# A hybrid network on one core: feed-forward weights folded by butterflies, and experts in an unrolled loop of alternating gathers and scatters

## The edit

In `mlp_weights` the sums and differences between 128-row tiles move from TensorE's accumulation to VectorE: for the down weights three butterfly stages of an addition and a subtraction over all eight tiles, for up and gate one addition and one subtraction for each of four column quarters. TensorE then makes one product for each output tile, 12 in all and 512 columns wide, into four buffers in place of two. The down weights are loaded first, the two large loads and the small ones go out from two engines' queues, and each consumer waits for its own load.

In `experts` the loop is written out for all 64 experts, the indices are read in place from `slot_token` in place of copies, the routing weight is read in place from the gathered rows, and the small GpSimd operation (`carry_on_pool`) ahead of each block of gathers and each scatter is gone. GpSimd issues one gather and one scatter in alternation, the scatter five experts behind the gather. At the end the two sums come back in four pieces each, and each piece is added when both its parts are there. The core of the diff:

```diff
--- before.py
+++ after.py
@@ -737,59 +737,99 @@
...
-        raw_dn = sb("raw_dn", [P, KI, D], F32)
+        sum_ug = sb("sum_ug", [P, KD, 2 * INTER], F32)
+        raw_dn = [sb(f"raw_dn{i}", [P, KI, D], F32) for i in range(2)]
...
+        jobs = [(w_dn[:, 2 * n:2 * n + 2, :].rearrange("p c n -> p (c n)"), [(c, D) for c in (2 * n, 2 * n + 1)]) for n in range(KI // 2)] + \
+               [(w_ug[:, a1, 512 * c:512 * c + 512], (a1, c)) for c in range(QU) for a1 in range(KD)]
 
         @block.sync
         def _(sp):
-            sp.dma_start(had[:], had_dram.rearrange("m p n -> p m n")).then_inc(landed, 16)
-            sp.dma_start(raw_ug[:], wug_dram.rearrange("(k p) n -> p k n", p=P)).then_inc(landed, 16)
-            sp.dma_start(su_u[:], su_dram).then_inc(landed, 16)
-            sp.dma_start(sc_u[:], scale_ug.partition_broadcast(P)).then_inc(landed, 16)
-            sp.dma_start(raw_dn[:], wdn_dram.rearrange("(k p) n -> p k n", p=P)).then_inc(landed, 16)
-            sp.dma_start(su_d[:], su_dp).then_inc(landed, 16)
-            sp.dma_start(sc_d[:], scale_dp.partition_broadcast(P)).then_inc(landed, 16)
+            sp.dma_start(raw_dn[0][:], wdn_dram.rearrange("(k p) n -> p k n", p=P)).then_inc(dn_in, 16)
+            sp.dma_start(raw_ug[:], wug_dram.rearrange("(k p) n -> p k n", p=P)).then_inc(ug_in, 16)
+
+        @block.scalar
+        def _(act):
+            nc.scalar.dma_start(had[:], had_dram.rearrange("m p n -> p m n")).then_inc(had_in, 16)
+            nc.scalar.dma_start(su_d[:], su_dp).then_inc(scales_in, 16)
+            nc.scalar.dma_start(sc_d[:], scale_dp.partition_broadcast(P)).then_inc(scales_in, 16)
+            nc.scalar.dma_start(su_u[:], su_dram).then_inc(scales_in, 16)
+            nc.scalar.dma_start(sc_u[:], scale_ug.partition_broadcast(P)).then_inc(scales_in, 16)
 
         @block.tensor
         def _(pe):
-            pe.wait_ge(landed, START + 16 * NLOAD)
-            for n, (dst, _, _, products) in enumerate(jobs):
-                if n >= 2:
-                    pe.wait_ge(scaled, START + n - 1)
-                width = dst.shape[-1]
-                for i, (which, moving) in enumerate(products):
-                    mm = nc.tensor.matmul(ps[n % 2][:, 0:width], had[:, which, :], moving, start=(i == 0),
-                                          stop=(i == len(products) - 1))
-                mm.then_inc(folded, 1)
+            pe.wait_ge(had_in, START + 16)
+            for n, (dst, of) in enumerate(jobs):
+                if n < KI // 2:
+                    pe.wait_ge(dn_ready, START + 2)
+                else:
+                    pe.wait_ge(ug_ready, START + 2 * (of[1] + 1))
+                if n >= 4:
+                    pe.wait_ge(scaled, START + n - 3)
+                if n < KI // 2:
+                    moving = raw_dn[STAGES % 2][:, 2 * n:2 * n + 2, :].rearrange("p c n -> p (c n)")
+                    nc.tensor.matmul(ps[n % 4][:], had[:, 2, :], moving, start=True, stop=True).then_inc(folded, 1)
+                else:
+                    a1, c = of
+                    nc.tensor.matmul(ps[n % 4][:], had[:, 0, :], sum_ug[:, a1, 512 * c:512 * c + 512], start=True, stop=True).then_inc(folded, 1)
...
+            def scale(n):
+                dst, of = jobs[n]
                 v.wait_ge(folded, START + n + 1)
-                nc.vector.scalar_tensor_tensor(dst, ps[n % 2][:, 0:dst.shape[-1]], sign, scale, ALU.mult, ALU.mult)\
-                  .then_inc(scaled, 1)
+                if n < KI // 2:
+                    for i, (c, w) in enumerate(of):
+                        ins = nc.vector.scalar_tensor_tensor(w_dn[:, c, :], ps[n % 4][:, w * i:w * i + w], su_d[:, c:c + 1], sc_d[:], ALU.mult, ALU.mult)
+                else:
+                    a1, c = of
+                    ins = nc.vector.scalar_tensor_tensor(dst, ps[n % 4][:], su_u[:, a1:a1 + 1], sc_u[:, 512 * c:512 * c + 512], ALU.mult, ALU.mult)
+                ins.then_inc(scaled, 1)
+
+            v.wait_ge(dn_in, START + 16)
+            for stage in range(STAGES):
+                span = 1 << stage
+                lower, upper = (raw_dn[stage % 2][:].rearrange("p (g two s) n -> p g two (s n)", two=2, s=span)[:, :, i, :] for i in range(2))
+                plus, minus = (raw_dn[(stage + 1) % 2][:].rearrange("p (g two s) n -> p g two (s n)", two=2, s=span)[:, :, i, :] for i in range(2))
+                for to, op in ((plus, ALU.add), (minus, ALU.subtract)):
+                    ins = nc.vector.tensor_tensor(to, lower, upper, op)
+                    if stage == STAGES - 1:
+                        ins.then_inc(dn_ready, 1)
+                    else:
+                        step.done(ins)
+                if stage < STAGES - 1:
+                    step.wait()
+            v.wait_ge(ug_in, START + 16)
+            for c in range(QU):
+                at = slice(512 * c, 512 * c + 512)
+                nc.vector.tensor_tensor(sum_ug[:, 0, at], raw_ug[:, 0, at], raw_ug[:, 1, at], ALU.add).then_inc(ug_ready, 1)
+                nc.vector.tensor_tensor(sum_ug[:, 1, at], raw_ug[:, 0, at], raw_ug[:, 1, at], ALU.subtract).then_inc(ug_ready, 1)
+                if c == 0:
+                    v.wait_ge(scales_in, START + 64)
+                scale(c)
+            for n in range(KI // 2, len(jobs)):
+                scale(n)
             v.wait_ge(scaled, START + len(jobs))
...
+    R, LAG = 8, 5
     ROW = D + E
+
+    BACK = 4
+    BT = NT // BACK
...
-            def step(i, e, m):
-                j = m % R
-                sp.wait_ge(y_psum, count(e - R + 1))
-                sp.dma_start(w_gu[j][:], gate_up_dram[bass.ds(e, 1)].rearrange("o (k p) f -> p (o k) f", p=P)).then_inc(w_landed[j], 16)
-                sp.dma_start(w_dn[j][:], down_dram[bass.ds(e, 1)].rearrange("o f d -> f (o d)")).then_inc(w_landed[j], 16)
-
-            walk(sp, step, lambda: None)
+            for e in range(E):
+                if e >= R:
+                    sp.wait_ge(y_psum, START + e - R + 1)
+                sp.dma_start(w_gu[e % R][:], gate_up_dram[e].rearrange("(k p) f -> p k f", p=P)).then_inc(w_landed[e % R], 16)
+                sp.dma_start(w_dn[e % R][:], down_dram[e]).then_inc(w_landed[e % R], 16)
             for par in range(2):
-                sp.wait_ge(added[par], 16 * (E // 2))
-                sp.dma_start((x_res, odd)[par][:], sums_dram[par][0:T, :].rearrange("(t p) d -> p t d", p=P)).then_inc(back[par], 16)
+                wait_added(sp, E - 2 + par)
+            for i in range(BACK):
+                for par in range(2):
+                    sp.dma_start((x_res, odd)[par][:, BT * i:BT * i + BT, :],
+                                 sums_dram[par][P * BT * i:P * BT * (i + 1), :].rearrange("(t p) d -> p t d", p=P)).then_inc(back[i], 16)
...
-            def gather(i, e, m):
-
-                pool.wait_ge(slot_ready, count(e + G))
-                pool.wait_ge(hT_psum, count(e + G - R))
-                pool.wait_ge(weight_ready, count(e + G - R))
-                carry_on_pool(nc, waits_p, 1 + m // G, carried, before(i))
-                for n in range(m, m + G):
-                    nc.gpsimd.indirect_dma_start(rows[n % R][:], None, rows_dram, bass.IndirectOffsetOnAxis(slot[n][:, 0:1], 0))\
-                      .then_inc(gathered[n % R], 16)
-
-            def scatter(i, e, m, carried_before):
-
-                n = (m - G) % STEP
-                pool.wait_ge(y_ready, count(e - G + 1))
-                wait_added(pool, i, m, G + 2)
-                carry_on_pool(nc, waits_p, 1 + STEP // G + m, carried, carried_before)
-                nc.gpsimd.indirect_dma_start(sums_dram[n % 2], bass.IndirectOffsetOnAxis(slot[n][:, 0:1], 0), y[n % R][:], None,
-                                             bounds_check=T + P - 1, oob_is_err=True, compute_op=ALU.add).then_inc(added[n % 2], 16)
-
-            def step(i, e, m):
-                if m % G == 0:
-                    gather(i, e, m)
-                if not isinstance(i, int) or m >= G:
-                    scatter(i, e, m, before(i))
-
-            def tail():
-                for m in range(G):
-                    scatter(E // STEP, E + m, m, PER * (E // STEP) - G)
-                for par in range(2):
-                    pool.wait_ge(added[par], 16 * (E // 2))
-
-            nc.gpsimd.memset(waits_p[:], 0.0).then_inc(waits_set, 1)
-            pool.wait_ge(waits_set, START + 1)
-            walk(pool, step, tail)
+            def gather(e):
+                if e >= R:
+
+                    pool.wait_ge(hT_psum, START + e - R + 1)
+                    pool.wait_ge(y_ready, START + e - R + 1)
+                nc.gpsimd.indirect_dma_start(rows[e % R][:], None, rows_dram, bass.IndirectOffsetOnAxis(slot_token[:, e:e + 1], 0))\
+                  .then_inc(gathered[e % R], 16)
+
+            def scatter(e):
+                pool.wait_ge(y_ready, START + e + 1)
+                if e >= 2:
+                    wait_added(pool, e - 2)
```

(194 more changed lines are left out.)

## The program it belongs to

```python
# feed-forward: fwht is the normalized Walsh-Hadamard transform of the last axis
x = fwht(x * SU_ug) / SCALE
x_up = x @ W_up.T * (Wscale_ug[:INTER] * SCALE)
x_gate = x @ W_gate.T * (Wscale_ug[INTER:] * SCALE)
x = silu(x_gate) * x_up                     # 1024 wide
x = fwht(x * SU_dp) / SCALE
x = x @ W_down.T * (Wscale_dp * SCALE)

# experts: 64 of them, 8 chosen per token, the first 128 tokens of each are kept
topw, topi = top_k(softmax(x @ router_weight.T), 8)
topw = topw / topw.sum(-1)
xe = x gathered to [64, 128, 256]
g, u = split(einsum('ech,ehf->ecf', xe, gate_up_proj))
ye = einsum('eci,eih->ech', silu(g) * u, down_proj)
y = sum over a token's experts of topw * ye
```

## Where the time went without the edit

| what | value |
|---|---|
| time, median of 3 runs | 4292.84 us (4292.46 to 4302.13) |
| the profiled execution: its time | 4296.88 us |
| the profiled execution: its span | 4295.1 us |
| TensorE busy | 3294.5 us, 77% of the span |
| VectorE busy | 2321.7 us, 54% |
| ScalarE busy | 1619.3 us, 38% |
| GpSimd busy | 1339.3 us, 31% |
| mean granted TensorE clock | 0.875 of full speed |

### One profiled run, no edit

The page is one execution under the profiler, slowest core; times in us unless marked ns, Lnnn a source line. Parts: engine busy times, 40 slices in busy tenths (PEclk is TensorE's granted clock), DMA queues, the critical chain, the costliest instruction groups (busy, mean ns, idle before and its releaser), DMA issues. The chain is left out here.

```text
span 4295.1 us, 60933 instructions
## 1 busy us (share of the span) xinstructions
PE 3294.5 (77%) x20044; PEld 2111.1 (49%) x20044; DVE 2321.7 (54%) x5418; ACT 1619.3 (38%) x3324; POOL 1339.3 (31%) x1543
## 2 busy tenths in 40 slices
PE   5889889789879999979978998984551677774452
PEld 2344445468734444548843444544451555554352
DVE  3666667232266676732247666757323666667421
ACT  1454546333235555643325555551111322221110
POOL 5324241032312222132222122123673221124573
PEclk8899999999979999989988999995775598995676
DMA  4222131100033223100033232213675000003576
GB/s 125 53 53 56 39 71 31 44 0 0 10 74 75 51 55 75 31 1 0 0 69 64 42 75 56 50 44 107 155 164 131 0 1 0 0 1 135 128 164 178
DMA packets 249284, 258.64 MB, mean 60 GB/s; under 512 B 34768, under 2 KB 224336, under 8 KB 248656
## 3 DMA queue, kind: packets, MB, share of 16 engines
q1 hardware_dynamic: 223024, 215.45, 20.0%
q0 software_dynamic: 24576, 37.77, 5.1%
q10 hardware_dynamic: 1440, 2.36, 0.4%
HBM read 167.44 MB, written 86.84 MB: 59 GB/s over the span
## 5 line engine op out<-in xcount | busy, mean ns | idle before, releaser
L681 DVE TENSOR_REDUCE attn_m<-attn_ps_a 128x1 f32<-128x512 f32 (+3 forms) x1920 | 1110.0, 629 | 348.0 <-PE attn_ps_a L523 205.4
L611 ACT ACTIVATE attn_probs<-attn_ps_s 128x512 f32<-128x512 f32 (+2 forms) x1920 | 941.5, 562 | 404.3 <-PE attn_ps_s L455 324.7
L455 PE MATMUL attn_ps_s<-attn_qs,attn_ks 99*128 99x512 bf16 (+3 forms) x2304 | 696.9, 333 | 127.8 <-ACT attn_probs L611 68.9
L523 PE MATMUL attn_ps_a<-attn_ks,attn_qs 96*128 96x512 bf16 (+3 forms) x2304 | 728.7, 338 | 20.6 <-DVE attn_m L681 13.0
L414 POOL TENSOR_SCALAR_AFFINE_SELECT attn_probs<-attn_probs 128x512 f32<-128x512 f32 x384 | 247.3, 649 | 1062.4 <-ACT attn_probs L611 1058.8
L473 PE MATMUL attn_ps_o<-attn_probs,attn_v_aug 128*32 128x512 f32 (+3 forms) x4608 | 457.2, 516 | 4.4 <-POOL attn_probs L414 4.4
L455 PEld LDWEIGHTS attn_ps_s<-attn_qs,attn_ks 99*128 99x128 bf16 x2304 | 209.5, 98 | 482.3 <-ACT attn_probs L611 187.8
L526 PE MATMUL attn_ps_a<-causal_q,ident_b 128*128 128x128 bf16 x1536 | 316.4, 225 | 0.0
L523 PEld LDWEIGHTS attn_ps_a<-attn_ks,attn_qs 96*128 96x128 bf16 x2304 | 227.8, 99 | 149.6 <-DVE attn_m L681 55.1
L884 POOL TENSOR_TENSOR mlp_mid_lo<-mlp_whole,mlp_mid_hi 128x512 fp32r<-128x512 f32 x128 | 164.1, 1287 | 393.4 <-ACT mlp_mid_hi L901 393.4
L473 PEld LDWEIGHTS attn_ps_o<-attn_probs,attn_v_aug 128*32 128x32 f32 x4608 | 123.5, 112 | 246.5 <-issue 199.7
(11 more groups left out here) (284 smaller groups left out, 6373.2 us busy)
## 6 DMA issues: line engine op xcount, KB each, us to landing
stacks<-attn_cq SPq DMA_DIRECT2D x96, 384.0 KB, 2.4
attn_qs<-stacks SPq DMA_DIRECT2D x576, 64.0 KB, 3.7
attn_ks<-stacks SPq DMA_DIRECT2D x270, 128.0 KB, 4.1
moe1e_w_gu<-in_gate_up SPq DMA_DIRECT2D x64, 192.0 KB, 3.3
moe2e_w_gu<-in_gate_up SPq DMA_DIRECT2D x64, 192.0 KB, 3.4
moe_rows<-moe_rows SPq DMA_DIRECT2D x16, 640.0 KB, 4.5
moe_sums<-moe_zeros SPq DMA_DIRECT2D x2, 4224.0 KB, 17.9
moe_sums<-x_res SPq DMA_DIRECT2D x2, 4096.0 KB, 14.2
```

The lines of the kernel that those rows point to most:

```text
L455: mm = nc.tensor.matmul(bank[:, w * i:w * i + w], ks[r][0:KALL, h, 128 * kt:128 * kt + 128], qs[r][0:KALL, c, h, q0 - 512 * c:q0 - 512 * c ...
L523: mm = nc.tensor.matmul(bank[:, w * i:w * i + w], qs[r][0:KSUM, qt // 4, h, 128 * (qt % 4):128 * (qt % 4) + 128], ks[r][0:KSUM, h, k0:k0 + w],
L611: nc.scalar.activation(to, of, ACT.Exp, scale=DH ** -0.5).then_inc(p_ready, 1)
L681: nc.vector.tensor_reduce(to, of, AX.X, ALU.max, negate=False).then_inc(mine(u), 1)
```

## A guess before measuring

The fold and the two experts stages were taken to stand whole on the path, limited by VectorE and GpSimd's issue. Gains of 23 and 74 us make 97, less 4 kept back: 4200 us, range 4168 to 4230.

## Timing with the edit

Change in run time: -2.2%.

| what | before | after |
|---|---|---|
| time, median | 4292.65 us (4292.16 to 4302.13) | 4200.93 us (4199.20 to 4205.78) |
| ratio to before, 95% interval | | 0.9783 (0.9766 to 0.9800) |
| profiled execution: time and span | 4296.88 and 4295.1 us | 4202.29 and 4200.6 us |

What follows compares the result with a forecast made beforehand.

Steps and rivals of the forecast that it cites:

- the 4 us held back for queueing: Experts stages: 4 us kept back from the 97 us sum of gains, for queueing.
- 44 us of taking turns: Fold before: TensorE's accumulation and VectorE's scaling take turns from first product to last scaling, 820.8 to 864.9 us.
- 21 us of VectorE's work: Fold after: VectorE is the limit, with butterflies 6.7 us, sums 4.5 and scalings 9.9; 23 us come off.
- the part that runs while loads still land: Fold: work overlapping the loads takes away as much time as waits add, so 21 us stands.
- a landing fits between two scatters on one sum: Experts: a scatter lands after 4.6 us, less than 6.4 us until the next on its sum; GpSimd's issue sets the pace.
- without the small operations one expert needs ...: Experts: gather 0.95, scatter 1.62 and about 0.3 us of issue before each make 3.2 us, against 3.67 before.
- A stage was to gain 37 us: Each experts stage: pace about 28 us, earlier first scatter 2.5 and final additions 6.7; 74 us for two stages.
- not 28: Experts pace: 0.47 us saved per expert, times 60, about 28 us a stage.
- 3.67 us was read off one block: Experts before: four experts take 14.67 us on GpSimd, from 4092.43 to 4107.10, or 3.67 each.
- The 2.5 us at the start: Start of an experts stage: the first scatter stands behind six gathers, not eight, which gives 2.5 us.
- the 6.7 forecast: End of an experts stage: adding in pieces hides three of the four final additions, 6.7 us.
- The other side of the forecast: Experts: packets queue behind the gather just issued, landing doubles to 9.2 us, an expert takes 4.6; 4370 us, slower 0.04.

## Looking back

### Why the prediction was right

The forecast of 4200 us met 4200.93, 91.7 us under the time before. About 31 us of that came from the fold, which gave TensorE's accumulation to VectorE and started sooner, and about 63 from the two experts stages, where GpSimd now issues a gather in the time in which a scatter's landing was waited for; with the fold alone the kernel took 4263.6 us. The forecast's mechanisms held, but its sizes met by offset: the fold gave 8 us more than forecast, the experts 10 us less in two stages, and the 4 us held back for queueing were not needed. That the sum came within 1 us is luck.

**The fold: right about VectorE, short by 8 us.** Forecast were 23 us, from 44 us of taking turns to 21 us of VectorE's work. The work took 21.8 us (814.95 to 836.7), within 0.7 us of the sum. The failed step was that "the part that runs while loads still land" would only pay for waits. There was one wait of 1.1 us, and the overlap is a term of its own: VectorE starts 8.9 us after the attention layer's last addition starts, where TensorE started 17.5 us after it. With VectorE made to wait for all loads, the fold grew from 32.4 to 40.9 us. So of the 31.2 us some 8.5 are an earlier start, and the other 22.7 are less work. The start is earlier because the down weights go first (they landed about 16 us after that addition before, as the fifth load, and 8.8 us after it now) and have a semaphore of their own. Two engines' queues did not bring all loads in earlier: with everything awaited, the last one is there after 17.45 us, as before. The Trainium skill, DMA: Bandwidth & Descriptors, section "Issuing engines are not separate DMA queues", says that transfers started by several engines run on the same DMA engines and that only the time to start them is saved; these two numbers agree.

**The experts' pace: the main cause of the gain there, and it is the order.** Forecast was that a landing fits between two scatters on one sum, so that GpSimd's own issue sets the pace, 3.2 us an expert. A landing is the time from the start of a transfer's issue until its data have arrived. After the change GpSimd stands idle 0.30 us ahead of all but three or four issues of a stage: 0.99 + 0.30 + 1.59 + 0.30 is 3.18 us, and the mean from scatter to scatter is 3.11 to 3.12. With blocks of four gathers and four scatters put back, and nothing else, that mean was 3.45 and 3.53 us, nearly the 3.52 of before, and the kernel took 4246 us in place of 4201. So of the 63 us that the experts part is worth, the order alone is 45 by the medians (47 by the traces); the earlier additions at the end are 12, and the loop, the copies and the small operations together are about 5. In a block only two scatters can go out; the third has to wait until the first has landed. In the block that was read closely the first landed after 4.76 us and the third started 0.82 us after that, 5.58 us after the first, while two issues take 3.8, and the gathers that could fill that time had all been issued. Scattering older experts in the same blocks, whose results are long there, took 4251 us, and there too a scatter started 0.81 us after a landing: it is the landing and not a late result. In alternation a gather stands between two scatters, so 6.4 us pass between two on the same sum, and a landing of 4.6 us (the longest 5.6) fits in.

**The small GpSimd operations: counted in the wrong place.** The forecast took their removal as the source of the pace ("without the small operations one expert needs ..."). Put back into the alternating order they cost 13 us in all, 6.5 to 6.9 us a stage. In blocks their removal gained little beside the loop and the copies (222.0 us from first to last scatter became 217.1 and 222.4), because they stood in time that the landing took anyway: before, a scatter that waited started 0.83 us after the landing, with the small operation in between, and without it 0.82 us. Their removal alone, with blocks kept, was not run. They became a cost only once the issue was the limit.

**The sizes in the experts.** A stage was to gain 37 us and gained 31.2 and 32.3. The pace gave 25.5 and 26.1 us, not 28: 3.67 us was read off one block, and the mean over 63 steps was 3.52. The 2.5 us at the start did not come: from the first gather to the first scatter it is 12.6 and 13.1 us before and 12.9 and 13.1 after, since the first scatter waits for its result, not for the gathers ahead of it. The end gave 6.0 to 6.2 us of the 6.7 forecast: from the last scatter to the last addition's end 38.5 and 38.8 us became 32.5 and 32.6.

**The other side of the forecast did not happen.** A landing doubled by the gather ahead of it would have made the kernel slower. The median landing of scatters stayed at 4.5 to 4.6 us; that of gathers rose, from 2.9 to 3.8 us in the second stage, where nothing waits for it as long as scatters keep five experts behind. That distance is part of the gain: three behind, the kernel took 4436 us, because TensorE, by the program's order, finishes an expert only after it has transposed the rows of the one two places later, and GpSimd then stood 132 us of a stage ahead of scatters whose results were not there.

### What to carry to other kernels

Where one engine issues two kinds of transfers in order, and one of them has to wait for its own predecessor's landing, alternate the kinds and keep the waiting one far enough behind that its data are there: look in that engine's timeline for the gap that a block leaves, and for an order that puts useful issues into it. A cost that stands inside such a gap is not worth removing by itself; its price shows only once the gap is gone. When a stage begins with loads, count what it can do on the first of them as a term of its own.

### What the runs showed of the hardware

An instruction row of a GpSimd gather or scatter is its issue alone: 0.99 and 1.59 us, while the data land 3.8 and 4.5 to 4.6 us after its start (medians after the change). The Trainium skill, Perfetto Trace Analysis, section "DMA Instruction — SWDGE (GPSIMD)", says that the profile ends such a row when the last descriptor is written and not when the data have moved; the rows agree.

A GpSimd scatter that has to wait costs more than the wait: where nothing was left to wait for, it started 0.30 us after the issue ahead of it ended, and where something was, 0.81 to 0.82 us after the event. The event was a landing with blocks put back (landed at 4145.29 us, started at 4146.11; in the blocks of older experts at 4139.07 and 4139.88) and a result with the scatter three experts behind (4134.61 and 4135.43).

TensorE's granted clock followed the order of the gathers, with the same products in the stage. The same 100 us of the second experts stage, before and then after (us, busy time of each engine with instructions, then the granted clock, the DMA share and GB/s):

```profile
4030.00:4130.00 100.00, 59.64 (x336) 53.12 (x336) 24.68 (x112) 18.05 (x56) 76.78 (x89) 0.73 0.74 160
```

```profile
4030.00:4130.00 100.00, 59.60 (x385) 47.45 (x383) 22.48 (x65) 20.63 (x64) 81.05 (x63) 0.95 0.84 188
```

Both means are a mix of the two levels, half and full. With blocks of four put back, rows come in bursts and TensorE stands idle for 6.1 and 6.9 us between them; the mean clock is 0.73 there, and the first products after such a pause are recorded with 1.06 us for four passes, later ones with 0.60. In alternation rows come one expert at a time, and the clock is nearly full. It did not set the pace here, since TensorE is busy for 60 of these 100 us and GpSimd for 81. With the scatter three experts behind it did count: there the clock was 0.65 and 0.68 in the middle 280 us of the two stages, and in the two experts that were read closely the products ahead of the late result are all recorded at the slower 1.06 us, and the result came 7.35 us after the start of the gather that it hung on, where 6.3 were reckoned with.
